# Scan steps that hold an attend or transposed maxima lose their 256-column warm-up product

## The chip, the cores and the metric

The kernel runs on the eight cores of one Trainium2 chip, two cores for each of four batch elements. A time is device microseconds of the slowest core. Five engines work side by side on a core: TensorE (PE, its weight loads shown apart as PEld), VectorE (DVE), ScalarE (ACT), GpSimd (POOL) and SyncE (SP, which issues DMAs). They meet at semaphores only.

## What is computed

Four layers are applied to x of 4 x 512 x 128. The first holds the recurrence that concerns us; the rest is cross or causal attention, a feed-forward part and projections.

```
# layer 0, after its attention (8 heads, keys from ctx of 154 rows):
U = (layernorm(x) @ W_in.T + b_in) @ Bmat
def step(s, u_t):
    s = silu(s @ A.T) + u_t
    return (s, s)
_, states = scan(step, zeros(batch, 64), U)      # over time, one position after another
x = residual + states @ Cmat + mod
# layer 1: x = layernorm(attention(x, ctx) + x), 16 heads of 8
# layer 2: x += causal self attention(x); x += attention(x, ctx); x += mlp(gelu)
# layer 3: x = attention(layernorm(x), layernorm(ctx)), 16 heads of 64, + x
```

## The kernel before

Each core runs the whole recurrence of its batch element: 511 steps, one for each position behind the first. A step is one TensorE product of 65 x 1 (`bank<-states_and_inputs,params`, two passes in fp32) and one ScalarE `Silu` (L1380) that writes the next column of `states_and_inputs`. The product of step t + 1 waits for the Silu of step t, so the two engines pass the step back and forth, and TensorE would be free in between.

Into that gap `make_plan` puts other work. The table `STEPS` says at which step each item of three streams is issued: `main` (layers 0 and 1 for blocks of 128 rows, the keys and values of layer 2), `tile` (layer 2 for the core's first own block) and `context` (keys of layer 3). In each step the scan's product comes first on TensorE, then warm-up products, then the step's items in order. Kinds of items in this text:

- **max**: a product of queries and all keys, from which VectorE takes the row maxima (L1594).
- **transposed maxima** (`negmaxT`): four products of 3 or 6 columns of negated maxima with the identity, whose output VectorE casts into the query operand (L1549).
- **attend**: probabilities times values. The attend of the *left* keys (128 to 153) of four heads is one product 128 wide (`bank<-probs_left,L_values_left`), a *wide attend* here. That of a *full* tile of 128 keys is four products of one head each, 16 or 32 wide, side by side in the array, a *narrow attend* here (where the rows read `L_queries,L_values`, the probabilities lie in the query buffer of layer 3).
- weigh, attendedT, back, turn, project: the rest of an attention and the way to the next.

A warm-up product multiplies zero columns by zero weights (`warm_columns`, `warm_weights`) into a bank that nobody reads; it keeps TensorE busy. A scan step that holds nothing for TensorE has two, of 512 and of 128 columns (`WARM`). A step that holds something (a kind of `PE_KINDS`) has one of 256 columns (`WARM_LESS`), in `widths` of the scan's instruction on TensorE. The three steps that hold a *burst* (scores for all units of one or two blocks, 8 to 11 us long) have none, and the step behind each has four of 512. At the end of step t:

```
        kinds = {st.kind for st in plan[n_plan:]}
        if after_burst or kinds & PE_KINDS:
            scan.args = (t, () if after_burst else WARM_LESS, scan.args[2])
```

Counted by the plan, 357 steps have 512 + 128 columns, 148 have 256, 3 have none and 3 have four of 512. After the scan, from about 346 us, comes the rest of the block that ended last, in an order of its own (`TAIL`) that holds no scan step.

Of the kernel before, what the change touches and what calls it, by code (L numbers as in the profile page):

```python
# [130 lines left out]
WARM_LESS = (256,)  # L131
# [20 lines left out]
class Step:  # L152
# [5 lines left out]
        self.l, self.a, self.o, self.sp, self.xp, self.ln, self.nz, self.xd = (n[k] for k in EVENTS[7:])  # L158


STEPS = {
    "main": [34, 36, 38, 41, 44, 46, 47, 50, 52, 57, 57, 59, 59, 62, 65, 65, 68, 71, 71, 71, 71, 71, 71, 75, 78, 79,
# [31 lines left out]
def make_plan():  # L194
# [24 lines left out]
    def add(kind, *args, **events):  # L219
        assert not ("g0" in held and events.get("g0"))  # L220
        plan.append(Step(kind, args, count))
        for k, n in events.items():
            count[k] += n
# [352 lines left out]
    streams = {"main": sum(chunk, []), "tile": tile, "context": context_work}  # L576
    placed = {name: [(t, item) for t, item in zip(STEPS[name], [x for x in items if x])] for name, items in streams.items()}
    scanning[0] = True
    full_used[FULLS:] = [0] * LENT
    after_burst = False  # L580

    for t in range(1, T):
        now[0] = t
        add("scan", t, WARM, after_burst)
        scan, n_plan, after_burst = plan[-1], len(plan), False
        for name, items in placed.items():
            while items and items[0][0] <= t:
                item = items.pop(0)[1]
                after_burst = after_burst or isinstance(item, tuple)
                for step in item[1] if isinstance(item, tuple) else [item]:  # L590
                    step()
        kinds = {st.kind for st in plan[n_plan:]}
        if after_burst or kinds & PE_KINDS:
            scan.args = (t, () if after_burst else WARM_LESS, scan.args[2])
        if scan.args[2]:
            scan.args = (t, BURST_WARM, True)
    assert not any(placed.values())
# [54 lines left out]

def build(nc, x_dram, ctx_dram, select_dram, consts_dram, ones_dram, params_dram, out_dram):
    plan, total = make_plan()
    ctx = ExitStack()

# [1150 lines left out]
```

## Time and profile before

| | |
|---|---|
| median of 3 runs | 484.57 us (484.47 to 487.14) |
| profiled execution | 486.35 us |
| span of its slowest core (core 1) | 484.5 us, so 1.85 us lie around it |
| spans of its eight cores | 477.3 to 484.5 us |
| TensorE busy on core 1 | 453.0 us, 93% |
| weight loads, VectorE, ScalarE | 52%, 40%, 32% |
| warm-up products | 1023, 247.4 us busy |
| scan products | 1022 records, 141.2 us busy |

A matmul's busy time overlaps that of the next, since its end is modelled with its latency; starts are the times to compare. The granted clock (PEclk) is a share of 2.4 GHz: 1.00 or 0.50, and a number between them is a mean over both. An fp32 product stands as two records. Rows that are merged in the timeline name the start of the first of them and how many there are.

### The profile page before, as it was taken

How to read it: one execution, taken by the hardware profiler on the slowest of the kernel's cores; microseconds unless marked ns; L12 is line 12 of the kernel's file. 1: busy time of each engine (PE TensorE's matmuls, PEld its weight loads, DVE VectorE, ACT ScalarE, POOL GpSimd, SP SyncE). 2: the span in 40 equal slices, each digit the busy share in tenths (PEclk: the TensorE clock that was granted, in tenths of full speed). 3: DMA queues.
4: the chain of work that ended last, by engine and by line, in shares of the span. 5: the costliest groups of instructions: out<-in, count | busy, mean ns of one | idle time of the engine just before them, and what ended most of it. 6: DMA issues, size and time to landing. Idle time of an engine off the chain costs nothing.

```text
span 484.5 us, 9684 instructions; the slowest of 8 cores (477.3 to 484.5 us)
## 1 busy us (share of the span) xinstructions
PE 453.0 (93%) x3839; PEld 252.8 (52%) x3839; DVE 192.8 (40%) x573; ACT 156.5 (32%) x635; POOL 29.3 (6%) x61
## 2 busy tenths in 40 slices
PE   7889999999999999999999999999977789789996
PEld 2534556554444554556555545554644444348785
DVE  4740456133221211421352642254374684452622
ACT  3323236222323323272322238323542015134120
POOL 4073000000000000000000000000001000000000
PEclk9989999999999999699999999999999999999999
DMA  8903001200100001000022100011000100000000
GB/s 216 288 17 98 1 1 37 47 3 2 33 1 1 0 1 34 1 1 1 2 50 51 32 1 1 2 34 34 1 0 2 34 1 1 1 1 1 1 7 5
DMA packets 22032, 12.71 MB, mean 26 GB/s; under 512 B 18446, under 2 KB 21470, under 8 KB 21726
## 3 DMA queue, kind: packets, MB, share of 16 engines
q1 hardware_dynamic: 21700, 11.83, 9.2%
q8 instruction: 31, 0.51, 0.4%
q10 hardware_dynamic: 288, 0.27, 0.3%
q14 instruction: 13, 0.11, 0.1%
HBM read 9.11 MB, written 2.98 MB: 25 GB/s over the span
## 4 chain that ended last, share of the span: by engine, by line
PE 78%; DVE 9%; DMA 5%; issue 4%; ACT 2%; POOL 1%; SPq 1%; DVEq 0%; POOLq 0%
PE bank L965 75%; DMA parts_dram<-parts 2%; DVE negmax L1594 2%; PE bank L1220 1%; POOL rstd L949 1%; DMA context<-in_context 1%; DMA L2S_queries<-parts_dram 1%; DVE stats L1449 1%; DMA L2S_keys<-parts_dram 1%; DMA L_queries<-parts_dram 1%; PE bank L998 1%; ACT probs L1359 1%; PE bank L1235 1%; DVE normed L1463 1%; ACT L1380 1%
## 5 line engine op out<-in xcount | busy, mean ns | idle before, releaser
L965 PE MATMUL bank<-warm_columns,warm_weights 128*128 128x512 bf16 (+2 forms) x1023 | 247.4, 313 | 2.6 <-POOL warm_columns L901 1.2
L965 PEld LDWEIGHTS bank<-states_and_inputs,params 128*65 128x65 f32 x1022 | 102.2, 138 | 132.1 <-ACT states_and_inputs L1380 122.5
L1380 ACT ACTIVATE states_and_inputs<-bank 64x1 f32<-64x1 f32 x511 | 83.9, 164 | 202.0 <-PE bank L965 202.0
L965 PE MATMUL bank<-states_and_inputs,params 128*65 128x1 f32 x1022 | 141.2, 207 | 1.2 <-DVE states_and_inputs L1669 0.7
L965 PEld LDWEIGHTS bank<-warm_columns,warm_weights 128*128 128x128 bf16 x1023 | 90.7, 114 | 14.5 <-issue 7.6
L1594 DVE TENSOR_REDUCE negmax<-bank 128x2 f32<-128x320 f32 (+4 forms) x100 | 53.8, 549 | 72.3 <-PE bank L965 71.8
L1359 ACT ACTIVATE probs<-bank 128x512 f32<-128x512 f32 x56 | 32.6, 596 | 30.3 <-PE bank L965 29.5
L949 POOL TENSOR_TENSOR rstd<-rstd 128x1 f32<-128x1 f32 (+2 forms) x19 | 11.3, 592 | 349.7 <-DVE rstd L1454 349.7
L965 PE MATMUL bank<-L_keys,L_queries 96*128 96x160 bf16 (+2 forms) x96 | 24.9, 330 | 1.3 <-DMA L_queries<-parts_dram 0.9
L965 PE MATMUL bank<-L_queries,L_keys 102*128 102x128 bf16 (+4 forms) x224 | 23.3, 244 | 1.4 <-DVE L_queries L1549 0.8
L965 PEld LDWEIGHTS bank<-L_queries,L_keys 102*128 102x128 bf16 (+4 forms) x224 | 17.5, 125 | 8.4 <-DVE L_queries L1549 2.2
L965 PE MATMUL bank<-consts 128*128 128x512 bf16 (+3 forms) x56 | 18.3, 326 | 0.0
L1610 DVE COPY attended<-bank 128x512 f32<-128x512 f32 (+1 forms) x10 | 5.8, 585 | 26.4 <-PE bank L965 26.4
L1420 DVE TENSOR_SCALAR L_keys<-bank,params 64x160 f32<-64x160 f32 x16 | 6.1, 383 | 24.4 <-PE bank L965 24.3
L1549 DVE CAST L_queries<-bank 3x512 bf16<-3x512 f32 (+1 forms) x14 | 9.7, 696 | 12.7 <-PE bank L965 12.7
L1627 DVE RECIPROCAL reciprocals<-bank 128x16 f32<-128x16 f32 (+2 forms) x20 | 4.4, 218 | 23.9 <-PE bank L965 13.2
L965 PEld LDWEIGHTS bank<-L_keys,L_queries 96*128 96x128 bf16 (+1 forms) x96 | 10.8, 128 | 4.5 <-DMA L_queries<-parts_dram 1.1
L965 PE MATMUL bank<-L2S_keys,L2S_queries 96*128 96x512 bf16 x24 | 9.2, 386 | 3.4 <-DMA L2S_keys<-parts_dram 1.8
L1660 DVE TENSOR_TENSOR residual<-bank,residual 128x128 f32<-128x128 f32 (+1 forms) x10 | 3.2, 318 | 21.4 <-PE bank L965 21.4
L965 PE MATMUL bank<-consts,negmax_parts 128*6 128x128 bf16 (+2 forms) x98 | 9.4, 222 | 0.5 <-issue 0.3
L965 PE MATMUL bank<-parts,places 128*96 128x128 bf16 (+1 forms) x120 | 7.9, 223 | 2.0 <-issue 1.1
L965 PE MATMUL bank<-L2S_queries,L2S_keys 102*128 102x128 bf16 x96 | 9.3, 219 | 0.5 <-DVE L2S_queries L1549 0.3
(177 smaller groups left out, 412.0 us busy)
## 6 DMA issues: line engine op xcount, KB each, us to landing
params<-in_params SPq DMA_DIRECT2D x1, 2125.0 KB, 18.4
parts_dram<-parts SPq DMA_DIRECT2D x9, 192.0 KB, 2.3
params<-in_params SPq DMA_DIRECT2D x1, 1670.0 KB, 15.4
L2S_keys<-parts_dram SPq DMA_DIRECT2D x8, 96.0 KB
consts<-in_consts SPq DMA_DIRECT2D x1, 672.0 KB, 19.3
parts_dram<-parts SPq DMA_DIRECT2D x1, 576.0 KB, 3.2
L_queries<-parts_dram SPq DMA_DIRECT2D x2, 288.0 KB
L_queries<-parts_dram SPq DMA_DIRECT2D x6, 96.0 KB
```

Of the source, the lines that this page charges most:

```text
L949: nc.gpsimd.tensor_tensor(RS[0:p, 1, at:at + n], RS[0:p, 0, at:at + n], RS[0:p, 2, at:at + n], ALU.pow).then_inc(rstd_ready, 1)
L965: return nc.tensor.matmul(out, lhsT, rhs, start=start, stop=stop, skip_group_check=True)
L998: ins = nc.tensor.transpose(G0[:, b * C:(b + 1) * C], rows, ident())
L1220: ins = nc.tensor.transpose(G0[:, p * 128:(p + 1) * 128], OS[side][:, p * C:(p + 1) * C], ident())
L1235: nc.tensor.transpose(G1[:, 0:C], CTK[:, side, :], ident()).then_inc(g1_full, 1)
L1359: nc.scalar.activation(out, SBK[st.u % 2][:, 0:w], ACT.Exp).then_inc(p_ready, 1)
L1380: nc.scalar.activation(ZU[0:S, t:t + 1], SCAN[0:S, t:t + 1], ACT.Silu).then_inc(silu_ready, 1)
L1420: return nc.vector.tensor_scalar(out, in_, scale, bias, ALU.mult, ALU.add)
L1449: ins = nc.vector.bn_stats(ST[0:p, at + b, :], src[0:p, first + b, :])
L1549: nc.vector.tensor_copy(*negmax_rows(st)).then_inc(g0_free if st.args[-1] else g1_free, 1)
L1594: nc.vector.tensor_reduce(NMX[:, slot, h0:h0 + n_h], MB[i][:, 0:n_h * n].rearrange("p (h n) -> p h n", h=n_h), AXX, ALU.max, negate=True). ...
L1610: nc.vector.tensor_copy(OS[side][:, 0:n], OB[i][:, 0:n]).then_inc(o_free, 1)
```

## The change

A step that holds an attend or transposed maxima, and no burst, has no warm-up product. All other steps stay as they were, and so does the order of all other instructions on all engines.

```
+SMALL_TILES = {"attend", "negmaxT"}
...
         kinds = {st.kind for st in plan[n_plan:]}
         if after_burst or kinds & PE_KINDS:
-            scan.args = (t, () if after_burst else WARM_LESS, scan.args[2])
+            scan.args = (t, () if after_burst or kinds & SMALL_TILES else WARM_LESS, scan.args[2])
```

That takes one product of 256 columns out of 48 of the 511 steps: 13 with transposed maxima, 21 with a narrow attend, 14 with wide attends. 100 steps keep their 256 columns.

TensorE about 220 us into the span, where the attends of layer 1, block 0 stand (steps 307 to 311). Before:

```order
995 L965 MATMUL bank<-warm_columns,warm_weights 128x256
996 L965 MATMUL bank<-probs_left,L_values_left 128x128
997 L965 MATMUL bank<-states_and_inputs,params 65x1
998 L965 MATMUL bank<-warm_columns,warm_weights 128x256
999 L965 MATMUL bank<-L_queries,L_values 16x128 x4
1000 L965 MATMUL bank<-states_and_inputs,params 65x1
1001 L965 MATMUL bank<-warm_columns,warm_weights 128x512
1002 L965 MATMUL bank<-warm_columns,warm_weights 128x128
1003 L965 MATMUL bank<-states_and_inputs,params 65x1
1004 L965 MATMUL bank<-warm_columns,warm_weights 128x256
1005 L965 MATMUL bank<-L_queries,L_values 16x128 x4
```

The same place now:

```order
977 L966 MATMUL bank<-probs_left,L_values_left 128x128
978 L966 MATMUL bank<-states_and_inputs,params 65x1
979 L966 MATMUL bank<-L_queries,L_values 16x128 x4
980 L966 MATMUL bank<-states_and_inputs,params 65x1
981 L966 MATMUL bank<-warm_columns,warm_weights 128x512
982 L966 MATMUL bank<-warm_columns,warm_weights 128x128
983 L966 MATMUL bank<-states_and_inputs,params 65x1
984 L966 MATMUL bank<-L_queries,L_values 16x128 x4
```

The attends stand right behind the scan's product; the step between them, which holds nothing else, keeps both its warm-up products.

TensorE about 56 us into the span, transposed maxima of layer 0, block 1 (steps 44 to 46). Before:

```order
163 L965 MATMUL bank<-states_and_inputs,params 65x1
164 L965 MATMUL bank<-warm_columns,warm_weights 128x256
165 L965 MATMUL bank<-consts,negmax_parts 3x128 x4
166 L965 MATMUL bank<-states_and_inputs,params 65x1
167 L965 MATMUL bank<-warm_columns,warm_weights 128x512
168 L965 MATMUL bank<-warm_columns,warm_weights 128x128
169 L965 MATMUL bank<-states_and_inputs,params 65x1
170 L965 MATMUL bank<-warm_columns,warm_weights 128x256
171 L965 MATMUL bank<-consts,negmax_parts 3x128 x4
```

And now:

```order
163 L966 MATMUL bank<-states_and_inputs,params 65x1
164 L966 MATMUL bank<-consts,negmax_parts 3x128 x4
165 L966 MATMUL bank<-states_and_inputs,params 65x1
166 L966 MATMUL bank<-warm_columns,warm_weights 128x512
167 L966 MATMUL bank<-warm_columns,warm_weights 128x128
168 L966 MATMUL bank<-states_and_inputs,params 65x1
169 L966 MATMUL bank<-consts,negmax_parts 3x128 x4
```

Both halves of the maxima follow the scan's product directly.

## Rows read from the trace of the kernel before

**Rows 1.** Spans and granted clock of two of the cores.
```profile
core 0: 479.4 us, clock 0.996
core 1: 484.5 us, clock 0.986
```

**Rows 2.** The page of core 1, chain that ended last, shares by engine.
```profile
PE 78%; DVE 9%; DMA 5%; issue 4%; ACT 2%; POOL 1%; SPq 1%; DVEq 0%; POOLq 0%
```

**Rows 3.** Timeline of core 1, a step without items: start us, us, engine, operation.
```profile
150.81 0.16 ACT L1380 ACTIVATE states_and_inputs<-bank 64x1 f32<-64x1 f32 x1 [0.37 <-PE bank L965]
151.02 0.28 PE L965 MATMUL bank<-states_and_inputs,params 128*65 128x1 f32 x2
...
151.55 0.28 PE L965 MATMUL bank<-states_and_inputs,params 128*65 128x1 f32 x2
```

**Rows 4.** Timeline of ScalarE, core 1, first and last of the scan's 511 Silus.
```profile
33.37 0.16 ACT L1380 ACTIVATE states_and_inputs<-bank 64x1 f32<-64x1 f32 x1 [1.92 <-PE bank L965]
...
345.42 0.16 ACT L1380 ACTIVATE states_and_inputs<-bank 64x1 f32<-64x1 f32 x1 [0.37 <-PE bank L965]
```

**Rows 5.** The same two of core 0.
```profile
32.28 0.16 ACT L1380 ACTIVATE states_and_inputs<-bank 64x1 f32<-64x1 f32 x1 [1.78 <-PE bank L965]
...
340.79 0.16 ACT L1380 ACTIVATE states_and_inputs<-bank 64x1 f32<-64x1 f32 x1 [0.37 <-PE bank L965]
```

**Rows 6.** Timeline of core 1, step 307 (wide attend) and step 308 (narrow).
```profile
219.46 0.27 PE L965 MATMUL bank<-warm_columns,warm_weights 128*128 128x256 bf16 x1
...
219.57 0.39 PE L965 MATMUL bank<-probs_left,L_values_left 128*128 128x128 f32 x2
...
219.85 0.28 PE L965 MATMUL bank<-states_and_inputs,params 128*65 128x1 f32 x2
...
220.19 0.41 PE L965 MATMUL bank<-L_queries,L_values 128*16 128x128 f32 x8
...
220.53 0.28 PE L965 MATMUL bank<-states_and_inputs,params 128*65 128x1 f32 x2
```

**Rows 7.** Timeline of core 1, steps 44 to 47: transposed maxima twice.
```profile
55.92 0.28 PE L965 MATMUL bank<-states_and_inputs,params 128*65 128x1 f32 x2
...
56.26 0.20 PEld L965 LDWEIGHTS bank<-consts,negmax_parts 128*3 128x3 bf16 x4
...
56.58 0.28 PE L965 MATMUL bank<-states_and_inputs,params 128*65 128x1 f32 x2
...
56.69 0.70 DVE L1549 CAST L_queries<-bank 3x512 bf16<-3x512 f32 x1 [1.89 <-PE bank L965]
...
57.11 0.28 PE L965 MATMUL bank<-states_and_inputs,params 128*65 128x1 f32 x2
...
57.50 0.23 PEld L965 LDWEIGHTS bank<-consts,negmax_parts 128*3 128x3 bf16 x4 [0.18 <-issue]
...
57.84 0.28 PE L965 MATMUL bank<-states_and_inputs,params 128*65 128x1 f32 x2
```

**Rows 8.** Timeline of core 1, step 71: transposed maxima with no warm-up product.
```profile
71.30 0.28 PE L965 MATMUL bank<-states_and_inputs,params 128*65 128x1 f32 x2
71.50 0.20 PEld L965 LDWEIGHTS bank<-consts,negmax_parts 128*3 128x3 bf16 x4
```

**Rows 9.** Timeline of core 1, steps 318 to 320: first and last scan product.
```profile
226.03 0.28 PE L965 MATMUL bank<-states_and_inputs,params 128*65 128x1 f32 x2
...
227.84 0.28 PE L965 MATMUL bank<-states_and_inputs,params 128*65 128x1 f32 x2
```

**Rows 10.** Timeline of core 1, what TensorE waits for in step 280.
```profile
194.36 0.10 PEld L965 LDWEIGHTS bank<-L_keys,L_queries 96*128 96x128 bf16 x1 [1.06 <-DMA L_queries<-parts_dram]
```

**Rows 11.** Stretches of core 1: us, busy PE, PEld, DVE, ACT, POOL, then PEclk.
```profile
192.50:196.00 3.50, 2.64 (x22) 1.33 (x20) 0.88 (x2) 0.82 (x6) 0.00 (x0) 1.00 0.19 42
196.00:199.50 3.50, 3.50 (x25) 2.00 (x24) 1.12 (x4) 0.83 (x6) 0.00 (x0) 0.59 0.00 0
```

**Rows 12.** Timeline of VectorE, core 1: the normalised rows that step 456 turns.
```profile
314.26 0.35 DVE L1463 TENSOR_SCALAR normed_own<-residual_own,mean_var,rstd 128x128 f32<-128x128 f32 x1 [0.66 <-POOL rstd L949]
```

## The prediction

> **What bounds the kernel now.** I read the spans of the cores first. The slowest, core 1, takes 484.5 us at a mean clock of 0.986, core 0 only 479.4 at 0.996 [rows 1]. The chain that ended last lies on TensorE for 78% [rows 2], which says little by itself: a warm-up product that fills an idle gap is on that chain too. So I went to the timeline and measured steps of the scan, from scan product to scan product.
>
> A step without items takes 0.53 us, 151.02 to 151.55 [rows 3]. ScalarE starts its Silu 0.37 us after it ended the last one, and the next scan product starts 0.05 us after the Silu's end (150.81 + 0.16 = 150.97). This exchange is the floor of a step; the 640 warm-up columns lie inside it. On core 1 the first Silu starts at 33.37 and the last at 345.42 [rows 4]: 312.05 us for 510 intervals, where the floor would be 510 x 0.53 = 270.3. The other 42 us are steps in which TensorE holds up the next scan product, the three bursts above all. Of the 48 steps of the change, only those longer than 0.53 can give anything.
>
> **The change part by part.** Nothing is added or moved; 48 products of 256 columns go.
>
> *Narrow attends, 21 steps.* Step 308 starts its scan product at 219.85, its attend at 220.19, and step 309 starts at 220.53 [rows 6]: 0.68 us, 0.15 over the floor. It is TensorE that is late: the attend's eight passes run from 220.19 and the scan product comes behind them. When do they start without the warm-up product? No narrow attend of before has none, but transposed maxima do. With the product they start 0.34 us after the scan product (55.92 to 56.26) [rows 7], exactly like the attend. In step 71, which holds a burst and so no product, they start 0.20 us after it (71.30 to 71.50) [rows 8]. The views round to 0.01, so the gain lies between 0.13 and 0.14, and I take 0.13. The attend's own length stays, and the step becomes 0.55. The other 20 repeat this, four of layer 0 (32 wide) at 0.70 and so 0.57 after. Bounds of the unknown: not more than 0.15, the distance to the floor; not less than 0.11, by which the warm-up product holds back the product behind it in step 307 (219.46 to 219.57) [rows 6]. Sum: 21 x 0.13 = 2.73 us (2.3 to 3.2).
>
> The Trainium skill's page TensorE: Matmul & The Clock Gate (section Back-to-back issue gap) prices a product of N columns behind another at N/2.4 + 2.5 ns, 109 ns for 256. The row of step 307 agrees with it (0.11), the two rows of transposed maxima do not (0.13 to 0.14). By the page the narrow attends would give 21 x 0.11 = 2.3 us.
>
> *Transposed maxima, 13 steps.* Seven are like step 44: 55.92 to 56.58, about 0.65 us [rows 7]. Less 0.13 they reach the floor, so each gives 0.12: 0.84 us. Five start later, like step 46: scan product at 57.11, maxima only at 57.50, 0.39 behind it [rows 7]. The warm-up product doesn't cause this. VectorE casts the first half out of the same bank from 56.69 for 0.70 us, until 57.39, and TensorE waits for the bank. The cast follows the first half, so it moves with the steps around it, and the wait stays. In others of the five the wait is for VectorE's negated maxima, which hangs on an earlier step in the same way. I give these five nothing; if the wait were for TensorE after all, they would give 5 x 0.12 = 0.6. The thirteenth has its maxima behind a max product, so I price it by the spacing of 0.11. Sum: 0.95 us (0.9 to 1.6).
>
> *Wide attends, 14 steps.* In step 307 the attend starts at 219.57, and step 308 comes at 219.85, 0.53 after its predecessor: TensorE is ready when the Silu is. Eleven steps are like this and give nothing; ScalarE hides the edit, and without that cover it would be worth 0.11 each. Steps 318 to 320 stand next to each other, one with a `back` beside its attend and one with two attends: 226.03 to 227.84, 1.81 us where the floor is 1.59 [rows 9]. Step 318 falls to the floor with 0.11 less, step 319 keeps about 0.04 over it. Together they give 0.18 us.
>
> *What could be late next.* Three narrow attends stand between the start of a normalisation and step 456, which transposes its result. Those steps get 3 x 0.13 = 0.39 us shorter. The normalised rows are there at 314.26 + 0.35 = 314.61 [rows 12], and step 456 starts about 315.35 (its scan product), 0.74 later. It keeps 0.35 us of slack, so no new wait. The longest wait of the scan, step 280, is for a DMA of queries (1.06 us) [rows 10] issued 16 steps earlier, and no step of the change lies between: it moves along whole. The stage behind the scan has no changed step and moves along too.
>
> **Sum:** 2.73 + 0.95 + 0.18 = 3.86 us, on every core at its full clock. Against the profiled execution, 484.5 becomes 480.6, and with the 1.85 us around it 486.35 becomes 482.5. That execution lies 1.8 above the median of 484.57, which becomes **480.7 us**. By the bounds (2.3 + 0.9 + 0.1 = 3.3 up to 3.2 + 1.6 + 0.2 = 5.0) it is 479.6 to 481.3.
>
> **The rivals.**
>
> *The clock falls where the products are missing (it ends on the slower side).* Warm-up products are there to keep the granted clock, and the change takes them out of steps that stand close together: three groups, at 56 to 96, 219 to 232 and 305 to 317 us. What a fall costs is visible on core 1. It waits in step 280 [rows 10], PE is busy only 2.64 of 3.50 us, and then the clock is at 0.59 in the mean [rows 11], partly at 1.2 GHz. Its scan takes 312.05 us where core 0 needs 340.79 - 32.28 = 308.51 [rows 4, 5]: 3.5 us, of which up to 0.9 is the wait itself, so some 3 us a fall. One fall more on the slowest core makes 480.7 + 3 = 483.7, two make 486.7, three 489.7. It decides once two of the three groups fall on the same core: 3.86 gained, 6 lost. For it: a step with a wide attend stays as long as before and gives TensorE less to do. Against it: no step of these groups waits for anything like step 280 does; TensorE still issues products in each step, and idles 0.1 to 0.2 us at a time. [...] Chances: one fall that shows 10%, two or more 5%.
>
> *Half of the gain isn't there: the narrow attend starts no sooner.* If its eight weight loads, and not the warm-up product, set the 0.34, then only 0.84 + 0.11 + 0.18 = 1.1 us are left: 483.5 us. For it: eight loads and eight products have to be issued. Against it: transposed maxima with four of each start after the same 0.34. 7%.
>
> *The gain goes into the next wait.* If the slack at step 456 were nought, 0.39 would be given back, and a similar wait at one more place makes 0.8: 481.5 us. That is inside the forecast's range; 5%.
>
> *More than forecast.* If the slowest core has no fall at step 280, which needs a shorter DMA wait on all eight cores at once, it is as long as core 0: 479.4 + 1.85 - 3.86 = 477.4 us. Nothing in the change helps this; the three runs before lie at 484.5 and above, so it is rare. 7%.
>
> **How the numbers follow.** Forecast 66%, rivals 10 + 5 + 7 + 5 + 7. The forecast's own range is 479.6 to 481.4, with run to run noise of a few tenths on both sides. The wide range of 478.3 to 483.8 takes in the single fall, the missing half and part of the undisturbed case, and leaves out two falls and the rest of that case. About 1% (4.8 us) is what a measurement can tell from no change. Faster by over 1%, below 479.7: the undisturbed case and the upper end of the bounds, 20%. Slower by over 1%, above 489.4: three falls, 4%. Within 1%: 76%.
>
> **What would show each step.** In the changed kernel's timeline a narrow attend starts 0.20 to 0.21 us behind its scan product instead of 0.34, and the steps take 0.55. Steps with transposed maxima like step 44 take 0.53, those like step 46 keep about 0.73. Steps with one wide attend keep 0.53. First to last Silu on core 0 falls from 308.5 to 304.7 us. The granted clock shows no stretch at half that has an attend group right ahead of it. I am wrong if such a stretch shows on the slowest core, if narrow attends still start at 0.34, or if a product behind the attends (456 above all) waits for VectorE where it didn't before.

## The result and the profile after

| | before | after |
| --- | --- | --- |
| median of 4 runs each | 484.52 us | 478.01 us |
| profiled execution | 486.35 us | 478.55 us |
| span of its slowest core | 484.5 us (core 1) | 476.8 us (core 5) |

The ratio is 0.9856 (95% interval 0.982 to 0.9893): 1.4% faster. The medians lie 6.5 us apart, where 3.9 were forecast. The measured 478.01 lies 0.3 us below the wide range of 478.3 to 483.8.

The spans and clocks of the changed kernel, for [rows 1]:

```profile
core 0: 474.6 us, clock 0.996
core 1: 472.5 us, clock 1.000
...
core 5: 476.8 us, clock 0.996
core 6: 475.2 us, clock 0.993
```

Core 0 has the same clock as before and is 4.8 us shorter: 3.9 of them in the scan and 1.4 behind it, while its scan starts 0.5 later. Core 1 is 12.0 us shorter: 7.3 in the scan, where it has lost its fall, 3.0 because its scan starts earlier, and 1.7 behind it. What moves the start and the stage behind from one execution to the next was not looked into; the scan alone is compared from here on. The page of core 5: the shares of the engines (us, share of the span, instructions), then the chain, for [rows 2].

```profile
PE 447.2 (94%) x3791; PEld 249.7 (52%) x3791; DVE 192.8 (40%) x573; ACT 157.7 (33%) x635; POOL 29.3 (6%) x61
...
PE 81%; DVE 9%; issue 4%; ACT 2%; DMA 2%; POOL 1%; SPq 0%; DVEq 0%; POOLq 0%
```

PE's share of the chain grew though 48 products left it; what shrank is DMA, from 5 to 2%. The two parts of the result can be read apart. First the steps themselves: timeline of core 5, narrow attends, for [rows 6].

```profile
217.10 0.28 PE L966 MATMUL bank<-states_and_inputs,params 128*65 128x1 f32 x2
217.31 0.41 PE L966 MATMUL bank<-L_queries,L_values 128*16 128x128 f32 x8
217.65 0.28 PE L966 MATMUL bank<-states_and_inputs,params 128*65 128x1 f32 x2
```

The attend starts 0.21 us behind the scan product instead of 0.34, and the step takes 0.55 instead of 0.68. Transposed maxima on core 0, for [rows 7]; then its first and last Silu, for [rows 5]:

```profile
55.33 0.28 PE L966 MATMUL bank<-states_and_inputs,params 128*65 128x1 f32 x2
55.54 0.39 PE L966 MATMUL bank<-consts,negmax_parts 128*3 128x128 bf16 x4
55.86 0.28 PE L966 MATMUL bank<-states_and_inputs,params 128*65 128x1 f32 x2
```

```profile
32.81 0.16 ACT L1381 ACTIVATE states_and_inputs<-bank 64x1 f32<-64x1 f32 x1 [1.93 <-PE bank L966]
...
337.43 0.16 ACT L1381 ACTIVATE states_and_inputs<-bank 64x1 f32<-64x1 f32 x1 [0.37 <-PE bank L966]
```

The maxima take 0.53. The scan of core 0 takes 337.43 - 32.81 = 304.62 us; it was 308.51. That is 3.89 less, for a forecast of 3.86; 0.15 of it comes from step 280 (the table below).

The rest of the gain is at step 280. What its max product waits for, core 5, for [rows 10], and the stretches behind it (length, busy PE, PEld, DVE, ACT, POOL, then PEclk, DMA share, GB/s), for [rows 11]:

```profile
193.64 0.10 PEld L966 LDWEIGHTS bank<-L_keys,L_queries 96*128 96x128 bf16 x1 [0.38 <-DMA L_queries<-parts_dram]
```

```profile
195.50:199.00 3.50, 3.50 (x28) 1.51 (x27) 1.48 (x3) 1.15 (x7) 0.00 (x0) 1.00 0.00 0
199.00:206.00 7.00, 6.83 (x49) 3.30 (x49) 3.75 (x10) 2.96 (x12) 0.00 (x0) 1.00 0.00 0
```

Between the two slowest cores the wait goes from 1.06 to 0.38 us (on all eight from 0.37 to 1.06 before to 0.13 to 0.45), and the clock stays at full speed. Before, it fell behind step 280 on cores 1, 2 and 4 (for 10.2, 13.7 and 3.4 us); now on none. (In one of the four runs, that of 480.9 us, core 3 has a clock of 0.982; where it fell no trace shows.) Why is the DMA earlier? The queries are stored by one DMA that step 264 leads to, and loaded again by the next. Here is the DMA activity of core 1 before, 187 to 191 us in 40 slices of 0.1 us, busy tenths and GB/s, then packets by queue and the store's time to landing. Step 264 starts at 184.59.

```profile
DMA  0080000003899999984100000000000000000000
GB/s 0 0 164 0 0 0 0 0 0 77 202 241 220 225 223 223 223 162 69 3 10 15 10 18 18 18 10 0 0 0 0 0 0 0 0 0 0 0 0 0
...
q8 instruction: 1, 0.02, 2.2%
...
parts_dram<-parts SPq DMA_DIRECT2D x1, 192.0 KB, 3.1
```

The same for core 5 after, whose step 264 starts at 184.53:

```profile
DMA  0000000017999999931000000000000000000023
GB/s 0 0 0 0 0 0 0 0 26 179 246 246 236 243 233 236 384 80 23 0 0 0 0 0 0 0 0 0 0 0 0 0 0 0 0 0 0 8 61 72
...
q8 instruction: 1, 0.02, 1.7%
...
parts_dram<-parts SPq DMA_DIRECT2D x1, 192.0 KB, 2.2
```

One packet of 0.02 MB on the instruction queue stands in each window. The page counts 31 of them, 0.51 MB: pieces of 16 KB of code. Before, it shows in the slice at 187.2 (it starts at 187.28), 2.7 us behind step 264 and 0.6 ahead of the store's first packet, which then has a tail of 3 to 18 GB/s, until 189.7 (3.1 us from issue to landing). After, it comes at 188.6 (384 GB/s), 4.1 behind step 264, when the store is nearly done; there is no tail, and the store lands in 2.2. In these two kernels the piece takes 0.9 to 1.4 us. I read the tail as one of the 16 DMA engines: it is busy with the piece, and its share of the store comes late. (A count of packets in the experiment with the attends alone bears this out.) With 15 products fewer ahead of step 264, each a weight load and a matmul, TensorE would ask for this piece later relative to the steps. That was the theory for the experiments (theory A); the rivals were that the wait fell with the shorter steps themselves, or that fewer products alone changed the clock.

In the Trainium skill, page Runtime: NRT & Kernel Launch (section Instruction fetch mechanics), an engine refills its code in blocks of 16 KiB over a DMA queue of its own, at a cost that is mostly hidden. The size agrees with these rows; the cost is not hidden here.

### The profile page after: what moved, and what is told of

It reads as the page before. It is cut to its first block, busy times and chain, and to the rows that moved or that the text cites. A ratio compares the mean times of both kernels' runs of the same rounds, so it can differ in the third digit from the quotient of the medians.

```text
span 476.8 us, 9588 instructions; the slowest of 8 cores (472.2 to 476.8 us)
## 1 busy us (share of the span) xinstructions
PE 447.2 (94%) x3791; PEld 249.7 (52%) x3791; DVE 192.8 (40%) x573; ACT 157.7 (33%) x635; POOL 29.3 (6%) x61
## 4 chain that ended last, share of the span: by engine, by line
PE 81%; DVE 9%; issue 4%; ACT 2%; DMA 2%; POOL 1%; SPq 0%; DVEq 0%; POOLq 0%
PE bank L966 78%; DVE negmax L1595 2%; PE bank L1221 1%; POOL rstd L950 1%; DMA context<-in_context 1%; DVE stats L1450 1%; DMA L_queries<-parts_dram 1%; PE bank L999 1%; ACT probs L1360 1%; PE bank L1236 1%; DVE normed L1464 1%; ACT L1381 1%; ACT probs_left L1360 0%; PE bank L1305 0%; DMA parts_dram<-parts 0%
## 5 line engine op out<-in xcount | busy, mean ns | idle before, releaser
L966 PE MATMUL bank<-warm_columns,warm_weights 128*128 128x512 bf16 (+2 forms) x975 | 232.0, 312 | 2.6 <-POOL warm_columns L902 1.2
L966 PEld LDWEIGHTS bank<-states_and_inputs,params 128*65 128x65 f32 x1022 | 100.3, 135 | 133.0 <-ACT states_and_inputs L1381 123.2
L1381 ACT ACTIVATE states_and_inputs<-bank 64x1 f32<-64x1 f32 x511 | 85.0, 166 | 194.4 <-PE bank L966 194.4
L966 PEld LDWEIGHTS bank<-warm_columns,warm_weights 128*128 128x128 bf16 x975 | 83.7, 112 | 14.8 <-issue 8.1
```

The source lines that it names most:

```text
L966: return nc.tensor.matmul(out, lhsT, rhs, start=start, stop=stop, skip_group_check=True)
L1381: nc.scalar.activation(ZU[0:S, t:t + 1], SCAN[0:S, t:t + 1], ACT.Silu).then_inc(silu_ready, 1)
```

## The experiments

All twelve kernels compute the whole output; only warm-up products or step numbers differ. Each ratio is to the kernel before on the same chip.

**The kernel before, once more.** No edit.

> The kernel before, unchanged, for the granted clock and the span of each core in several runs. Theory A expects at least one core with a mean clock under 0.99 in nearly every run, since the wait in step 280 is long on all of them; theory B expects runs without one as often as in the changed kernel.

485.77 us, 0.9968 (0.9939 to 0.9997). The same program comes out 0.3% apart, so ratios closer than that tell nothing, and a difference in us hangs on which runs of it stand beside: these ten have 485.77, the other 25 on this chip 486.7. Cores 3 and 7 fell behind step 280 (scans of 312.4 and 312.3 us), the others took 308.6 to 309.4. As theory A expected, every run of the kernel before has a core with a mean clock of 0.989 or less: all ten here (2.3 such cores a run), and all 57 that stand beside the experiments (3.3 a run). Of the eight runs of the changed kernel four have one (0.5 cores a run).

**The code alone: 15 ordinary steps ahead of step 264 lose a product, the 48 steps keep theirs.** Those steps lie at the floor, so their length doesn't change; 512 columns stay of 640.

```
+        if t in (188, 192, 196, 201, 205, 210, 214, 219, 225, 229, 234, 239, 244, 248, 252):
+            scan.args = (t, (512,), scan.args[2])
```

> The kernel before, but 15 scan steps without items between steps 188 and 252 lose their second warm-up product (128 columns); all 48 steps of the change keep their 256 columns. Theory A: the 2.6 us that the change gave beyond its 3.9 come from TensorE's code. A 16 KB piece of it is loaded while the queries of step 264 are stored, and delays the store, the wait of step 280 and the clock behind it. Fifteen instructions less ahead of step 264 move that piece as the change does. A expects the store without the piece in it, a wait in step 280 under 0.3 us over the floor on most cores, and 482.0 us (2.5 below the kernel before) with the scan of an undisturbed core still at 308.5. Theory B (the longer waits were chance, or hang on the attends): 484.5 as before.

481.62 us, 0.9914 (0.9885 to 0.9943), 4.15 below the ten runs above. The scans take 308.4 to 309.0 on all cores: no step but 280 got shorter, and no clock fell in the scan. Over its ten runs 0.5 cores a run have 0.989 or less, as in the changed kernel. Theory A had priced this at 2.5 us only. The slowest core's wait at step 280, and its DMA activity, 187.7 to 191.7 us (step 264 at 184.91):

```profile
193.95 0.10 PEld L967 LDWEIGHTS bank<-L_keys,L_queries 96*128 96x128 bf16 x1 [0.34 <-DMA L_queries<-parts_dram]
```

```profile
DMA  0000028999999890000000000000000000001011
GB/s 0 0 0 0 0 56 205 256 241 238 238 236 236 185 233 8 0 0 0 0 0 0 0 0 0 0 0 0 0 0 0 0 0 0 0 20 31 5 31 31
```

The piece lies under the store's last slice (233 GB/s), and no tail follows.

**The change with its code put back.** The changed kernel, where the same 15 steps get one product more, with as many columns.

```
+        if t in (188, 192, 196, 201, 205, 210, 214, 219, 225, 229, 234, 239, 244, 248, 252):
+            scan.args = (t, (256, 256, 128), scan.args[2])
```

> The changed kernel, but the same 15 steps have their 640 columns in three warm-up products (256, 256, 128) in place of two, so TensorE streams the same columns with 15 instructions more ahead of step 264. Theory A: the piece of code is loaded under the store again, step 280 waits 0.3 to 0.9 us over the floor and the clock falls on two or three cores: 480.7, about 2.6 over the changed kernel, the scan of an undisturbed core still at 304.6. Theory B: 478.0, like the changed kernel.

481.88 us, 0.9898 (0.9846 to 0.9951): 3.9 below the ten runs of the kernel before, 4.8 below the other 25. The forecast's 3.9 lies inside the interval, but so does the whole change's 0.9856, so the time alone doesn't part them. The cores do: in all four runs some have 0.989 or less, 2.25 a run. Spans and clocks; DMA activity of core 1, 185.5 to 189.5 us (step 264 at 183.51); its wait at step 280; the stretch behind it:

```profile
core 1: 480.8 us, clock 0.979
core 2: 472.5 us, clock 1.000
core 3: 479.3 us, clock 0.982
```

```profile
DMA  0000070000000289999997300000000000000000
GB/s 0 0 0 0 0 164 0 0 0 0 0 0 0 51 192 246 251 238 230 225 225 159 74 15 18 18 18 5 0 0 0 0 0 0 0 0 0 0 0 0
```

```profile
192.87 0.10 PEld L968 LDWEIGHTS bank<-L_keys,L_queries 96*128 96x128 bf16 x1 [0.66 <-DMA L_queries<-parts_dram]
```

```profile
194.00:206.00 12.00, 11.99 (x78) 6.88 (x77) 4.86 (x12) 3.27 (x19) 0.00 (x0) 0.56 0.00 0
```

The piece is back ahead of the store (186.0), so are the tail, the wait and the fall, here on cores 1, 3 and 7 for 13.7 us each. Their scans take 309.0 to 309.4, those of the others 305.1 to 305.4, and 306.3 on core 6, which waits 1.09 us without a fall. A fall with its wait costs some 3.9 us, the shorter steps give their 3.5 to 4 beside it. A rival by which the shorter steps themselves mend the wait is out: all eight cores wait 0.40 to 1.17 us again.

**128 columns instead of 256 in the 48 steps.** As many instructions as before, half the columns.

```
-            scan.args = (t, () if after_burst else WARM_LESS, scan.args[2])
+            scan.args = (t, () if after_burst else (128,) if kinds & SMALL_TILES else WARM_LESS, scan.args[2])
```

> The kernel before, but the 48 steps have a warm-up product of 128 columns in place of 256: the same number of instructions, half of the columns. By the spacing of products (53 ns for 128 columns) an undisturbed scan gets shorter by 21 x 0.053 + 7 x 0.053 and a little for the rest, 1.6 us: 306.9. Theory A: code and store stay where they were, the falls of the clock stay too, so 482.9. Theory B, or one in which the falls hang on the time that the attends take: fewer falls, 481 or less.

483.09 us, 0.9927 (0.99 to 0.9953), where theory A expected 1.6 us; scans of 307.1 to 307.8 where nothing fell, and one fall behind step 280, on core 6 (312.2). Fewer columns with the code in its old place keep the wait (step 280 takes 0.86 to 1.45 us) and leave the fall to chance on each core: all ten runs have cores of 0.989 or less, 2.3 a run. A narrow attend's step takes 0.63 us, for 0.68 and 0.55: the first 128 columns are worth 0.05, the product of 128 that is left 0.08.

**Only the attends (35 steps, 8 of them ahead of step 264)**, and **only the maxima (13 steps, 7 ahead of it)**:

```
-SMALL_TILES = {"attend", "negmaxT"}
+SMALL_TILES = {"attend"}
```

> Only the 35 steps with an attend lose their product; the 13 with transposed maxima keep it. By the timeline of the changed kernel the narrow attends give 21 x 0.131 and steps 318 to 320 a little: the scan of an undisturbed core gets 2.9 us shorter (308.6 to 305.7). Eight of the products stand ahead of step 264, so the piece of code starts about 1 us later than in the kernel before, at 3.6 behind the start of step 264 and still inside the store: theory A (the piece of code delays the store, the wait of step 280 and the clock) expects the store to end after 4.5, the falls to stay, and the kernel 2.9 below before. If the falls hang on the time in the attends, it is 5 or more below.

```
-SMALL_TILES = {"attend", "negmaxT"}
+SMALL_TILES = {"negmaxT"}
```

> Only the 13 steps with transposed maxima lose their product. Seven give 0.12 and the one behind a max product 0.07: the scan of an undisturbed core is 0.95 us shorter (307.7). Seven products stand ahead of step 264, so the piece of code starts at about 3.5 and still meets the store. Theory A: falls stay, 1 us below before. If the changed kernel's missing falls came from the maxima: 3.5 below.

Attends alone: 485.42 us, 0.9997 (0.9959 to 1.0034). Maxima alone: 488.2, 1.0048 (1.0015 to 1.008). Neither half gains, though its steps are as short as in the whole change (0.55 and 0.53). I had expected 2.9 and 1 us, so these two missed: theory A had the direction right and the price of a later store too small. With 8 products fewer the piece moves only to 3.5 to 4.5 us behind step 264, under the store. Core 1 of the attends' kernel, 187.4 to 191.4 us (step 264 at 184.58), and its wait:

```profile
DMA  0000049999999620000000000000000000000000
GB/s 0 0 0 0 3 102 228 246 241 392 220 225 228 141 54 0 0 0 0 0 0 0 0 0 5 8 10 8 10 8 3 0 0 0 0 0 0 0 0 0
...
parts_dram<-parts SPq DMA_DIRECT2D x1, 192.0 KB, 3.9
```

```profile
195.41 0.10 PEld L966 LDWEIGHTS bank<-L_keys,L_queries 96*128 96x128 bf16 x1 [2.10 <-DMA L_queries<-parts_dram]
```

The piece falls into the middle of the store (392 GB/s), whose last packets come a microsecond behind the rest: it ends 5.9 us behind step 264 (5.9 to 6.4 on the eight cores), step 280 waits twice as long as before, and all eight cores fall. On seven of the eight cores 49 of the store's 784 packets, one sixteenth, start only when the piece has ended (on core 1 it is 21), and they take 0.9 to 1.0 us: one of 16 DMA engines carries the piece first and its share of the store behind it. With 7 fewer the piece comes at 3.0 to 3.2, the store ends at 5.0 to 5.6, and five cores fall.

**Each half with the piece moved all the way.** The two kernels above, and ordinary steps without their second product, 7 and 8 of them, so that 15 are missing again.

```
+        if t in (188, 196, 205, 214, 225, 234, 244):
+            scan.args = (t, (512,), scan.args[2])
```

> As the kernel with the attends only, and 7 scan steps without items between 188 and 244 lose their second warm-up product (128 columns), so that 15 products are missing ahead of step 264 as in the changed kernel. It gives the attends their own price. Theory A (the piece of code decides over the wait and the falls): the piece starts after 4.1, the store ends at 4.3, step 280 takes 0.53 to 0.7, an undisturbed scan 305.7, and the kernel is 5 to 6 us below before, where the attends alone gave 1. Rival: the attends alone gave little for a reason of their own, and it stays at 1 us.

```
+        if t in (188, 196, 205, 214, 225, 234, 244, 252):
+            scan.args = (t, (512,), scan.args[2])
```

> As the kernel with the transposed maxima only, and 8 scan steps without items between 188 and 252 lose their second warm-up product, again 15 products less ahead of step 264. Theory A: store and step 280 as in the changed kernel, an undisturbed scan of 307.6, and 3.5 to 4.5 us below before, where the maxima alone were 2 above. Rival: as with the maxima alone.

Attends 479.83 us, 0.9884 (0.9833 to 0.9935); maxima 480.62, 0.9897 (0.9856 to 0.9939). Seven or eight products in steps at the floor take 1.1% off the attends' kernel (0.9997 to 0.9884) and 1.5% off the maxima's. The store ends 4.3 to 4.4 behind step 264 on all cores of both. Step 280 waits 0.10 to 0.55 us in both, and no core falls there. The slowest core of each, the attends' kernel first:

```profile
core 3: 478.0 us, clock 0.993
```

```profile
core 0: 478.7 us, clock 0.996
```

Both lie below every slowest core that had a fall at step 280. Scans take 305.5 to 306.0 with the attends (core 3: 307.9, with a fall at 260 us), 307.4 to 308.4 with the maxima: their steps' parts are about 2.9 and 0.9 us. Theory A had expected 5 to 6 us for the first, which came (by the ratio 5.6), and 3.5 to 4.5 for the second, which gave a little more (5.0).

**The changed kernel, once more.** No edit.

> The changed kernel, unchanged, on the same chip as the three others, for its spread and for a comparison with them. 5 to 7 us below before; store end 4.3 us behind step 264 on all cores in the profiled run; a fall behind step 280 on at most one core.

478.21 us, 0.9844 (0.9806 to 0.9882), scans of 304.7 to 305.3, no fall at step 280: the first result stands.

**The wait alone: the maxima one step later.** The kernel before, with steps 280 to 297 of the table one later, so that the queries have 0.53 us more.

```
-        ... 280, 282, 284, 286, 288, 290, 292, 294, 294, 297,
+        ... 281, 283, 285, 287, 289, 291, 293, 295, 295, 298,
```

> The kernel before, with all 256-column products and the same code, but the maxima of layer 1, block 1 and what follows up to the burst stand one step later (281 to 298 in place of 280 to 297), so that 0.53 us more pass between the queries' store and the product that needs them. It tells the wait apart from what stands around it. If the wait is what lets the clock fall: the wait shrinks to at most 0.5 us, no fall behind it on nearly all cores, and about 2.5 us below before, although the piece of code still delays the store. If code or transfer make the clock fall in another way: as before.

484.68 us, 0.9975 (0.9947 to 1.0003), which is no proof of a gain. The trace tells more. The wait where the max product now stands, and stretches of core 1 (columns as above):

```profile
193.00 0.10 PEld L965 LDWEIGHTS bank<-L_keys,L_queries 96*128 96x128 bf16 x1 [0.35 <-DMA L_queries<-parts_dram]
```

```profile
186.00:200.00 14.00, 13.84 (x106) 6.33 (x104) 3.42 (x8) 4.32 (x26) 0.00 (x0) 1.00 0.13 29
370.00:384.00 14.00, 10.03 (x68) 5.98 (x66) 8.75 (x28) 0.59 (x1) 0.55 (x1) 1.00 0.13 29
384.00:392.00 8.00, 7.26 (x21) 2.38 (x19) 6.51 (x13) 0.00 (x0) 0.00 (x0) 0.58 0.00 0
```

The store still ends late (4.5 to 4.9 us behind step 264), but the wait is 0.35 us (0.39 at most on the others), no core falls there, and over ten runs 1.0 cores a run have a clock of 0.989 or less, where the kernel before has 3.3: it is the wait that brings the fall, not the piece of code by itself. The expected 2.5 us came only in part, since the two slowest cores (482.5 and 482.4) now had a fall in the stage behind the scan, at 385 us, after a stretch in which PE was busy 10.0 of 14 us. That this shift moved the other fall there is not shown; on other cores it didn't come.

**The change with the maxima one step later.** The same edit of the table on the changed kernel.

> The changed kernel, with the maxima of layer 1, block 1 and what follows up to the burst one step later, as in the run before on the kernel before. If the rest of step 280's wait (0 to 0.25 us on a core, and now and then a fall behind it) is still worth something, it is up to 0.5 us below the changed kernel and the version to keep; if not, the same within 0.3.

479.27 us, 0.9851 (0.9803 to 0.9898), no different from the change run beside it (0.9844). Where the wait is already short, later maxima have nothing to mend.

**Further in the same direction: max products too.**

```
-SMALL_TILES = {"attend", "negmaxT"}
+SMALL_TILES = {"attend", "negmaxT", "max"}
```

> The changed kernel, and the steps with a max product lose their 256 columns too: 95 steps in all. For how far this goes. A max product stands right behind the scan product in time for the next, so most of these steps are at 0.53 already, and they can give some 0.5 us. Against it stand the clock, with less for TensorE in 47 more steps, and the code: 31 products less ahead of step 264 move the piece by 4 us, under the load of the queries (6.2 to 8.6 behind step 264), which theory A expects to end later, with a wait in step 280 of 0.3 us or more. I expect 1 to 3 us over the changed kernel, still below before.

490.33 us, 1.0109 (1.0068 to 1.0151). Another 47 steps lose their product, and the clock falls in four places on six cores and in three on the other two (at 130, 200, 285 and 338 us). It isn't the piece this time: it comes 6.4 us or more behind step 264, and the store ends at 4.3. Core 1:

```profile
core 1: 489.0 us, clock 0.941
```

```profile
120.00:130.00 10.00, 9.71 (x74) 4.41 (x72) 1.49 (x4) 3.04 (x19) 0.00 (x0) 1.00 0.18 41
130.00:150.00 20.00, 19.81 (x123) 11.22 (x123) 4.58 (x11) 5.09 (x31) 0.00 (x0) 0.57 0.00 1
```

Scans take 312 to 317 us. I had expected 1 to 3 us over the changed kernel and still less than before; it is 12 above the one and 1.1% above the other. Nor did step 280 wait longer for the moved piece: 0.10 to 0.31 us on seven cores.

## Why the prediction was wrong, point by point

**The change part by part: right in its sum, with one part mis-sized.** On core 0, step by step against before:

| | forecast | measured |
| --- | --- | --- |
| narrow attends (21) | 2.73 us | 2.75 |
| transposed maxima like step 44 (7) | 0.84 | 0.86 |
| those that wait (5) | 0 | about 0 |
| the one beside a max product | 0.11 | 0.07 |
| wide attends of 318 to 320 | 0.18 | 0.05 |
| step 280 and the one behind it | 0 | 0.15 |
| sum | 3.86 | 3.89 |

The price read off a product-free step elsewhere, 0.13 from [rows 7, 8], held for a tile it had never been seen on. By the 109 ns of the Trainium skill (TensorE: Matmul & The Clock Gate, Back-to-back issue gap) the estimate would have been 2.3 us for the narrow attends, which gave 2.75. The wide attends were mis-sized in the other direction, and the wait at step 280, put at nothing, made up for it: that the sum is met to 0.03 is in part luck. From the start of step 318 to that of 321 core 5 takes 1.76 us, for 1.81 in [rows 9]:

```profile
222.76 0.28 PE L966 MATMUL bank<-states_and_inputs,params 128*65 128x1 f32 x2
...
224.52 0.28 PE L966 MATMUL bank<-states_and_inputs,params 128*65 128x1 f32 x2
```

So a product that leaves the full-width attends of these steps gives 0.02 to 0.03 us each, not the 0.11 that I carried over from the spacing in step 307.

**The step that failed** stands under "What could be late next": the wait of step 280 "is for a DMA of queries (1.06 us) [rows 10] issued 16 steps earlier, and no step of the change lies between: it moves along whole". I looked only at work between the issue and the wait. What makes the store late is a load of code, and its place hangs on how many instructions TensorE has run since the start, those of the 15 changed steps ahead of step 264 included. Work of each engine from the start to that load, core 1 before and core 1 of the kernel with the max products too (columns as above; xN is the number of instructions):

```profile
0.00:187.28 187.28, 178.79 (x1447) 91.08 (x1447) 65.36 (x208) 61.00 (x299) 21.65 (x47) 0.99 0.17 48
```

```profile
0.00:194.41 194.41, 184.21 (x1446) 95.71 (x1447) 65.40 (x208) 62.66 (x306) 21.65 (x47) 0.95 0.18 48
```

In all traces and on all cores this load, the twelfth, comes behind 1442 to 1454 matmuls and as many weight loads, while step 264 moves from 1426 matmuls (before) to 1394 (max products too). On all eight cores the wait at step 280 became shorter, and on those where the clock used to fall, the fall went. With the code put back, the waits and three falls are back, and the kernel is 3.9 to 4.8 us below before: near the forecast. None of the three signs that I had named came, since all of them looked at the changed steps or the clock right behind them.

**The rivals.** "More than forecast" came true near its price (477.4, worked out for a profiled execution, which took 478.55), but I gave it 7% with the sentence "Nothing in the change helps this". The change is what helps it. "The clock falls where the products are missing" didn't come in the traces: in the two profiles of the changed kernel no core has a fall in or right behind any of the three groups. With the max products' steps bare too the clock does fall. "The narrow attend starts no sooner" is out by 0.21 for 0.34. "The gain goes into the next wait" is out by the scan of core 0, which got shorter by the whole sum; step 456 of core 1 keeps the 0.35 us of slack that was forecast.

**The chances.** The 76% for "within 1%" rested on a slowest core that keeps its fall. [rows 1] showed a distance of 5 us between two cores, more than the change itself was priced at; whatever decides such a distance deserved a search for its cause, not a single sentence.

The two parts don't add up fully: by the ratios the code alone gives 0.9% and the steps alone 1.0%, the change 1.4 to 1.6%, though the intervals leave room for a full sum. Each is a difference of a slowest core among eight, and a core's time is the start of its scan (30.2 to 34.0 us), the scan, and what lies behind it (135.1 to 135.6 us, on some cores up to 137.9). Without the fall another core sets the time: after, it is core 5, whose scan starts last of all, at 33.97. How much of the remainder that explains was not worked out.

## What to carry to other kernels

Price a removed product by a step that already lacks it, not by its columns; that step may hold another tile. Before calling a DMA wait untouched, look in its window for packets on the instruction queue: adding or taking away TensorE instructions ahead moved them against the transfers here, and half an edit can be worse than none (1.0048) where the whole gives 0.9856. When the slowest core has a fall of the clock and others don't, find the wait ahead of it first, since an edit elsewhere may move it.

## What the runs showed that I had not expected

A 16 KB load of code on one queue delays the end of a 192 KB store on another from 4.3 to between 4.4 and 6.4 us behind step 264. Where the two meet, the store ends 0.8 to 1.0 us behind the end of the load (0.6 on one core). So the later the load starts, the later the store ends, until it slips behind:

| products taken out ahead of step 264 | load starts, behind step 264 | store ends |
| --- | --- | --- |
| none | 2.5 to 3.1 us | 4.4 to 5.1 us |
| 7 | 3.0 to 3.2 | 5.0 to 5.6 |
| 8 | 3.5 to 4.5 | 5.9 to 6.4 |
| 15 | 4.1 to 5.0 | 4.3 to 4.4 |
| 31 | 6.4 to 6.9 | 4.3 |

The start is that of the record: on one core of the kernel with 8 products less it stands at 4.45 and the store is late all the same, while with 15 less a load at 4.1 delays nothing, so when the DMA engine was taken is not shown exactly. That it is TensorE's code is inferred from counts: in the kernel before these loads stand 188 to 309 TensorE instructions apart, with 4 to 33 of ScalarE and 0 to 38 of VectorE between them.

In the traces of all kernels but the one with the max products too, no core fell behind a wait of up to 0.65 us at step 280. With 0.66 to 1.65 us 14 of 23 did (0.66 fell, 1.35 did not), and with 1.88 to 2.28 all eight. But a fall needs no such wait: without warm-up products beside the max products PE was busy 9.71 of 10 us, and the clock went to 0.57 in the mean over the next 20. The busy time on the page gave no sign of that fall.
